# Probability-weighted sums over eight TensorE array places instead of four, with the order of one iteration changed to match

## What was changed

- The two rows s of a pair are now summed apart. Head h of row s writes column half (h + s) % 2 and bank 2s + h // 2 of four banks, so that eight consecutive matmuls lie on eight places. The banks of the output projection hold the sums of row 1 for that while, so the sums wait for `y_kept` of the pair before.
- For row 1 the heads then lie swapped in their pairs on the partitions; a copy of w_out with its halves of 64 partitions exchanged, made by four DMAs, is used for that row.
- TensorE's iteration becomes v(t), scores(t), output projection(t-2), q(t+1), sums(t-1), k(t+1). ScalarE takes exponents and q before the high part of the sums; VectorE masks and finds maxima before it adds the residual, and makes the low part between the two divisions.
- Each row of x and k has margins of its own, so that the tokens need no wrap around the pair; `xT` is read in two pieces of 256. The last two pairs' sums stay on four places.

```diff
+        ps_oy = psum("ps_oy", [P, KH + TOGETHER, RING])
+        ps_o, ps_y = ps_oy[:, 0:KH], ps_oy[:, KH:KH + TOGETHER]
...
+        def o_by_rows(t):
+            if t == LAST - 1:
+                return ps_o, heads_out(t)[:, 0], heads_out(t)[:, 1]
+            hi, lo = (oT[:, part].rearrange("p k (s q) -> p s k q", s=TOGETHER) for part in range(2))
+            return ps_oy[:, :, 0:SEQ].rearrange("p (s k) q -> p s k q", s=TOGETHER), hi, lo
...
+            def turn_over_w_out():
+                sp.wait_ge(wo_high_made, 1)
+                sp.wait_ge(wo_split, 1)
+                for src, dst in ((wo_hi, wo_hi_other), (wo_lo, wo_lo_other)):
+                    sp.dma_start(dst[0:D].bitcast(F32), src[D:2 * D].bitcast(F32)).then_inc(wo_other_in, 16)
+                    sp.dma_start(dst[D:2 * D].bitcast(F32), src[0:D].bitcast(F32)).then_inc(wo_other_in, 16)
...
+            ROW_KEYS = (*range(0, HB, 2), *range(1, HB, 2))
+            def weigh(o, t, s, m, h, c, opens=True, closes=True):
+                lanes = slice(QB * h, QB * (h + 1))
+                probs = probT[lanes, t % 2, HB * KB * s:HB * KB * (s + 1)]
+                return mm(window(o[D * c:D * (c + 1)], (QB * (m - 1)) % SEQ, 2 * QB),
+                          v_sb[lanes, t % 2, HB * s + m], window(probs, (KB * m - QB) % (HB * KB), KB),
+                          start=opens and m == ROW_KEYS[0], stop=closes and m == ROW_KEYS[-1])
+            def weigh_rows(t):
+                pe.wait_ge(p_turned, TOGETHER * (t + 1))
+                if t >= 1:
+                    pe.wait_ge(y_kept, TOGETHER * t)
+                for m in ROW_KEYS:
+                    for s in range(TOGETHER):
+                        for h in range(HEADS):
+                            last = weigh(ps_oy[:, KH * s + h // 2, 0:SEQ], t, s, m, h, (h + s) % 2)
+                last.then_inc(o_done, 1)
...
             for t in range(LAST):
                 project_v(t)
+                scores(t)
                 if t >= 2:
                     project_out(t - 2)
-                scores(t)
+                project_q(t + 1)
                 if t >= 1:
-                    weigh_pair(t - 1)
-                project_q(t + 1)
+                    weigh_rows(t - 1)
                 project_k(t + 1)
... (ScalarE, for t >= 2; for t = 1 q comes before the exponents)
-                o_high(t - 1)
+                    for s in range(TOGETHER):
+                        exponent(t, s)
+                    for m in range(KH):
+                        keep_q(t + 1, m)
+                o_high(t - 1)
                 for m in range(KH):
                     keep_k(t + 1, m)
... (VectorE)
                 turn_v(t)
-                if t >= 2:
-                    keep_y(t - 2)
                 if t == 0:
                     lower_by_rows(t)
                 else:
                     mask_scores(t)
                     find_peaks(t)
+                if t >= 2:
+                    keep_y(t - 2)
+                divide_exps(t, 0)
                 if t >= 1:
                     o_low(t - 1)
-                for s in range(TOGETHER):
-                    divide_exps(t, s)
+                divide_exps(t, 1)
```

More of the change, by code:

```diff
@@ L68, in banded_attention @@
     HALO = BAND
-    LINE = 16
+    TOKENS, KEYS = slice(HALO, HALO + SEQ), slice(0, SEQ)
     GS = C // GROUPS
@@ L188, in quad @@
             return stat_ring[:, n % SLOTS, C * start:C * (start + TT)]
-        xT = sb("xT", [P, 2, 2, KH, HALO + RING + LINE], F32R)
+        xT = sb("xT", [P, 2, 2, KH, TOGETHER, HALO + SEQ], F32R)
         q_apart = sb("q_apart", [P, KH, NB, 2, QB])
-        k_sb = sb("k_sb", [P, KH, RING])
+        k_sb = sb("k_sb", [P, KH, HALO + RING + HALO])
         score = sb("score", [P, NB, KB])
@@ L199, in banded_attention @@
         x_centred = sb("x_centred", [P, KH, RING])
+        wo_hi_other = sb("wo_hi_other", [P, KH, C], F32R)
+        wo_lo_other = sb("wo_lo_other", [P, KH, C], F32R)
         ring = psum("ring", [P, 2 * KH, RING])
-        ps_o = psum("ps_o", [P, KH, RING])
-        ps_y = psum("ps_y", [P, TOGETHER, RING])
+        ps_oy = psum("ps_oy", [P, KH + TOGETHER, RING])
+        ps_o, ps_y = ps_oy[:, 0:KH], ps_oy[:, KH:KH + TOGETHER]
         ps_bias = ps_y[:, 0, 0:C]
@@ L248, in banded_attention @@
         wo_split = sem("wo_split")
+        wo_other_in = sem("wo_other_in")
         bq_made = sem("bq_made")
@@ L267, in banded_attention @@
         v_turned = sem("v_turned")
+        margins_cleared = sem("margins_cleared")
         apart_cleared = sem("apart_cleared")
@@ L310, in last_weighed @@
             return (ring[:, QV], ps_o)[s][:, :, 0:SEQ]
+        def o_by_rows(t):
[3 more added lines that the diff above has]
+            return ps_oy[:, :, 0:SEQ].rearrange("p (s k) q -> p s k q", s=TOGETHER), hi, lo
         def heads_out(t):
-            return xT[:, 0, :, :, HALO:HALO + RING] if t == LAST - 1 else oT[:]
+            spare = xT[:, 0].rearrange("p h k s c -> p h k (s c)")
+            return spare[:, :, :, 0:RING] if t == LAST - 1 else oT[:]
         def projected(t, u, n):
@@ L407, in store @@
                 sp.dma_start(out_pairs[:, t], residual_of(t)).then_inc(y_out, 16)
+            def turn_over_w_out():
[4 more added lines that the diff above has]
+                    sp.dma_start(dst[D:2 * D].bitcast(F32), src[0:D].bitcast(F32)).then_inc(wo_other_in, 16)
             for t in range(LAST):
                 load_residual(t)
+                if t == 1:
+                    turn_over_w_out()
                 if t == LAST - 1:
@@ L533, in three, with by_rows @@
                 return mm(o, l_lo, r_hi, start=False, stop=k == KH - 1)
+            def by_rows(ap):
+                return ap.rearrange("p (s c) -> p s c", s=TOGETHER)
             def turned_product(t, bank, m, tokens):
@@ L538, in turned_product @@
                 for k in range(KH):
-                    last = three(ring[:, bank], w_hi[:, k, cols], w_lo[:, k, cols],
-                                 xT[:, h, 0, k, tokens], xT[:, h, 1, k, tokens], k)
+                    last = three(by_rows(ring[:, bank]), w_hi[:, k, cols], w_lo[:, k, cols],
+                                 xT[:, h, 0, k, :, tokens], xT[:, h, 1, k, :, tokens], k)
                 return last
@@ L546, in part @@
                 def part(keys, w, h, start=False, done=None):
-                    tokens = slice(0, RING) if keys else slice(HALO, HALO + RING)
                     for k in range(KH):
@@ L554, in part @@
                             cols = slice(C * keys + P * m, C * keys + P * (m + 1))
-                            last = mm(ring[:, KH * keys + m], w[:, k, cols], xT[:, 0, h, k, tokens],
+                            last = mm(by_rows(ring[:, KH * keys + m]), w[:, k, cols], xT[:, 0, h, k, :, TOKENS],
                                       start=start and k == 0, stop=done is not None and k == KH - 1)
@@ L561, in project_first @@
                 pe.wait_ge(w_high_made[1], KH)
-                pe.wait_ge(first_wrapped[0], 1)
                 part(1, w_hi, 0, start=True)
@@ L569, in project_first @@
                 part(0, w_hi, 1, done=q_done)
-                pe.wait_ge(first_wrapped[1], 1)
                 part(1, w_hi, 1, done=k_done)
@@ L578, in project_q @@
                 for m in tiles:
-                    turned_product(t, QV.start + m, m, slice(HALO, HALO + RING)).then_inc(q_done, 1)
+                    turned_product(t, QV.start + m, m, TOKENS).then_inc(q_done, 1)
             def project_k(t, tiles=range(KH)):
@@ L587, in project_k @@
                 for m in tiles:
-                    turned_product(t, KS.start + m, KH + m, slice(0, RING)).then_inc(k_done, 1)
+                    turned_product(t, KS.start + m, KH + m, TOKENS).then_inc(k_done, 1)
             def project_v(t, tiles=range(KH)):
@@ L592, in project_v @@
                     pe.wait_ge(w_made, 3)
+                    for h in range(2):
+                        pe.wait_ge(first_wrapped[h], 1)
                 if t >= 2:
@@ L601, in project_v @@
                         pe.wait_ge(q_kept, m + 1)
-                    last = turned_product(t, QV.start + m, 2 * KH + m, slice(0, RING))
+                    last = turned_product(t, QV.start + m, 2 * KH + m, KEYS)
                 if tiles[-1] == KH - 1:
@@ L618, in scores @@
                 pe.wait_ge(k_kept, KH * (t + 1))
+                if t == 0:
+                    pe.wait_ge(margins_cleared, 1)
                 if t == LAST:
@@ L621, in scores @@
                 for n in range(NB):
+                    first = KB * (n % HB)
                     for m in range(KH):
[L623 to L626, removed]
+                        last = mm(ring[2 * QB * m:2 * QB * (m + 1), KS.start + n // HB, first:first + KB],
+                                  q_apart[:, m, n].rearrange("p e i -> p (e i)"),
+                                  k_sb[:, m, QB * n:QB * n + KB])
@@ L627, in scores @@
                 last.then_inc(s_done, 1)
```

(80 more changed lines are left out.)

## What the kernel has to compute

```
_gn(v, G=32):  (v - mean) / sqrt(var + 1e-5)   per image and group of 8 channels
qkv  = x2 @ w_in.T + b_in                      x2: rows of 256 tokens, 256 channels
s    = einsum('bhid,bhjd->bhij', q, k) / sqrt(64);  s[|i-j| > 16] = -inf
attn = softmax(s);  o = einsum('bhij,bhjd->bhid', attn, v)
y    = o @ w_out.T + b_out
out  = x + y
```

## The kernel as it stood

| what | value |
|---|---|
| time, median of 3 (lowest to highest) | 373.51 us (372.95 to 374.44) |
| span of the profiled execution, slowest core (all cores) | 371.3 us (369.2 to 371.3) |
| busy PE / PEld / DVE / ACT / POOL | 84 / 72 / 74 / 55 / 39 % of the span |
| chain that ended last, by engine | PE 64%, DMA 16%, issue 8%, DVE 5% |
| chain, largest lines | PE ring 44%, DMA stat_ring 11%, PE ps_y 11%, PE ps_o 8% |
| granted TensorE clock from about 140 us on | 0.9 or more of full in every slice |

### Profiler output for the unedited kernel

The page is one execution under the profiler, slowest core; times in us unless marked ns, Lnnn a source line. Parts: engine busy times, 40 slices in busy tenths (PEclk is TensorE's granted clock), DMA queues, the critical chain, the costliest instruction groups (busy, mean ns, idle before and its releaser), DMA issues.

```text
span 371.3 us, 11063 instructions; the slowest of 8 cores (369.2 to 371.3 us)
## 1 busy us (share of the span) xinstructions
PE 311.0 (84%) x4370; PEld 265.6 (72%) x4370; DVE 275.7 (74%) x522; ACT 202.7 (55%) x425; POOL 144.1 (39%) x111
## 2 busy tenths in 40 slices
PE   0086635137979999999999999999999999999997
PEld 0074434125967778988889888898888988889886
DVE  0097668599777898877686876868768687788895
ACT  0099999698437556365362643626346173460660
POOL 1010010010013997827447283562936639253011
PEclk9999975556798999999999999999999999999999
DMA  7999999999980310404133040441404314061006
GB/s 188 324 342 362 342 332 346 316 331 333 333 264 19 101 58 2 104 14 116 45 72 98 20 116 25 93 90 28 115 4 114 77 42 114 3 171 56 7 4 171
DMA packets 23075, 52.82 MB, mean 142 GB/s; under 512 B 1136, under 2 KB 18288, under 8 KB 22256
## 3 DMA queue, kind: packets, MB, share of 16 engines
q1 hardware_dynamic: 23024, 52.12, 46.8%
HBM read 43.72 MB, written 8.39 MB: 140 GB/s over the span
## 4 chain that ended last, share of the span: by engine, by line
PE 64%; DMA 16%; issue 8%; DVE 5%; SPq 3%; ACT 3%; DVEq 0%; ACTq 0%
PE ring L436 44%; DMA stat_ring<-in_x_rest 11%; PE ps_y L436 11%; PE ps_o L436 8%; DMA unit_mine<-in_unit 5%; SPq L387 3%; PE ring L453 1%; ACT x_raw L752 1%; ACT w_lo L768 1%; DVE prob L1208 1%; DVE v_sb L1169 1%; DVE total L1204 1%; DVE probT L1215 0%; DVE peak L1133 0%; DVE score L1128 0%
## 5 line engine op out<-in xcount | busy, mean ns | idle before, releaser
L436 PE MATMUL ring<-xT,w_hi 128*128 128x512 f32 x384 | 122.5, 403 | 0.2 <-DVE v_sb L1169 0.2
L436 PEld LDWEIGHTS ring<-xT,w_hi 128*128 128x128 f32 x384 | 70.1, 189 | 20.9 <-issue 4.8
L1025 DVE BATCH_NORM_STATS2 lane_stat<-stat_ring 128x6 f32<-128x256 f32 (+1 forms) x214 | 60.1, 365 | 33.0 <-DMA stat_ring<-in_x_own 20.3
L436 PE MATMUL ring<-xT,w_lo 128*128 128x512 f32 x192 | 75.0, 397 | 0.0
L956 POOL TENSOR_TENSOR xT<-x_centred,xT 128x1024 fp32r<-128x1024 f32 x15 | 35.9, 2396 | 79.7 <-ACT xT L793 79.1
L848 ACT ACTIVATE oT<-ps_o 128x1024 fp32r<-128x1024 f32 x14 | 14.4, 1028 | 81.3 <-PE ps_o L436 81.3
L952 POOL TENSOR_SCALAR x_centred<-x_raw,neg_mean 128x512 f32<-128x512 f32 x30 | 54.7, 1830 | 5.6 <-DVE xT L1099 5.6
L819 ACT ACTIVATE q_apart<-ring,bq 64x512 f32<-64x512 f32 x62 | 42.1, 681 | 2.1 <-PE ring L436 1.4
L453 PE MATMUL ring<-unit_mine,stat_ring 128*128 128x128 f32 x128 | 20.9, 301 | 25.9 <-DMA unit_mine<-in_unit 18.8
L436 PE MATMUL ps_y<-wo_hi,oT 128*128 128x256 f32 x224 | 42.6, 282 | 0.0
L436 PEld LDWEIGHTS ring<-xT,w_lo 128*128 128x128 f32 x192 | 36.1, 188 | 8.8 <-issue 0.3
(11 more groups left out here) (123 smaller groups left out, 449.7 us busy)
## 6 DMA issues: line engine op xcount, KB each, us to landing
stat_ring<-in_x_rest SPq DMA_DIRECT2D x3, 4096.0 KB, 24.3
stat_ring<-in_x_own SPq DMA_DIRECT2D x2, 4096.0 KB, 22.6
x_raw<-in_x_own SPq DMA_DIRECT2D x16, 512.0 KB, 6.3
out<-x_raw SPq DMA_DIRECT2D x13, 512.0 KB
stat_ring<-in_x_rest SPq DMA_DIRECT2D x3, 2048.0 KB, 22.2
stat_ring<-in_x_rest SPq DMA_DIRECT2D x12, 512.0 KB, 22.5
out<-x_raw SPq DMA_DIRECT2D x5, 256.0 KB
w_in<-in_w_in_t SPq DMA_DIRECT2D x1, 512.0 KB, 13.7
```

Of the source, the lines that this page charges most:

```text
L436: return pe.matmul(o, l, r, start=start, stop=stop)
L1025: last = dve.bn_stats(lane_stat[:, u, g].rearrange("p e s -> p (e s)"), slot(piece)[:, :, first:first + GS])
```

## Expected

TensorE was taken to bound the stage of pairs, its sums bound by places. 373.5 - 11.2 (0.8 in each of 14 iterations) - 0.7 (first sums' wait) + 1.3 (residual wait) gave about 363 us, range 359.5 to 367.5.

## Timing with the edit

The edit cost 11.1% of the run time.

| | before | after |
|---|---|---|
| time, median (lowest to highest), 4 runs each, same chip | 373.23 us (372.21 to 374.44) | 414.78 us (413.69 to 417.06) |
| ratio, with its 95% interval | | 1.111 (1.106 to 1.117) |
| span of the profiled execution | 371.3 us | 412.7 us |

A forecast was written before the change was run, and what follows sets the result against it.

The forecast's parts named there:

- the end of the lowering: VectorE's lowering ends at 6.15 us, residual additions near 7.7, TensorE arrives after 7.8; 0.1 us per iteration taken off, 1.3 in all.
- the rate, one matmul every 8 ns: In the weighted sums on eight places: an instruction every 8 ns, now 16, which no row shows.
- bound by their places and not by issue: Weighted sums on TensorE: 0.063 us per instruction and place, so eight places take 1.01 us, a saving of 1.01.
- one more change of array shape: TensorE's new order: four changes of array shape per iteration instead of three, the extra one put at 0.2 us.
- The 0.7 us wait of the first sums for the transposed probabilities: At the first sums: this wait goes, saving 0.7 us of the total.
- A net 0.7 per iteration: Stage of pairs: 0.8 us saved in each of 14 iterations, less 0.1 us for the sums' wait for the residual addition.
- TensorE bounds the stage of pairs: Stage of pairs: the chain of waits runs through TensorE without a gap, 15.67 us per iteration, weighted sums 2.02.
- The strongest way to be slower: Sums: eight places overlap no more than four, the extra shape change costs 0.2 us fourteen times, 376 us; chance of slower 0.05.

## Review

### Why the prediction was wrong

**The outcome.** The prediction was 363 us, 3% faster; measured were 414.78 us, 11% slower, ratio 1.111 (1.106 to 1.117). Two new losses made it so: the weighted sums waited for VectorE, which GpSimd had held up (about 1.4 us in 12 of 14 iterations), and TensorE stood still behind the sums (1.3 to 2.7 us in 10 of 14), depending on where its blocks of instructions end. The first stood in the sum at 0.1 us per iteration, the second not at all. With GpSimd's bias addition cut to 8 of 256 channels the changed kernel took 388.3 us, 24.6 us less than the 412.9 that the changed kernel would take on that chip; with 128 TensorE instructions added ahead of the stage of pairs 385.3 us, 27.6 less; with both 365.2 us, 47.7 less and a ratio of 0.982 (0.978 to 0.986) to the kernel before. The two overlap by 24.6 + 27.6 - 47.7 = 4.5 us, and with both out no wait of TensorE is left in an iteration.

**The step that failed first: the end of the lowering.** The prediction saw that the sums would have to wait for the residual addition, and priced that at 0.1 us per iteration, 1.3 us in all (14 times 0.1 is 1.4). It let VectorE mask, find maxima and lower the scores in the same time as before, so that the residual addition would end just as TensorE came to the sums. The lengths were taken over from the old order and with them an unspoken condition: that GpSimd was then doing something harmless. GpSimd's work hangs on the end of v, since ScalarE makes the high part of x only then. The new order pulls the scores, and all that VectorE does with them, 2.9 us forward against v. Before, GpSimd's bias addition ran just ahead of the lowering, as the timeline of an iteration of the kernel before shows (its lowering began at 250.14):

```profile
246.71 2.36 POOL L943 TENSOR_TENSOR x_raw<-x_raw,b_out 128x1024 f32<-128x1024 f32 x1
249.05 3.73 POOL L952 TENSOR_SCALAR x_centred<-x_raw,neg_mean 128x512 f32<-128x512 f32 x2
```

In the changed kernel that addition ran from 247.33 to 249.73 and the lowering began at 247.81, was held until the addition had ended, and took 3.07 us for 1.29. The sums then waited about 1.4 us for the residual addition in 12 of the iterations, 16.8 us together. With the bias addition cut to 8 of 256 channels the wait was gone. The trace of the kernel before already had one such meeting, in an iteration whose lowering came early:

```profile
140.01 2.41 POOL L943 TENSOR_TENSOR x_raw<-x_raw,b_out 128x1024 f32<-128x1024 f32 x1
...
141.24 2.33 DVE L1140 TENSOR_TENSOR score<-score,peak 128x512 f32<-128x512 f32 x2
```

The Trainium skill, SBUF — State Buffer, section SBUF: two separate sides, calls the ports that VectorE and GpSimd share an exclusive lock, taken for a whole instruction by the one that starts first, and counts among its users a VectorE operation with two SBUF inputs, against a GpSimd operation that reads SBUF. The trace agrees for GpSimd operations on two SBUF tensors: the lowering, with two SBUF inputs, was held by 1.78 us, while the mask with one input in PSUM took 1.23 us beside a GpSimd operation of the same kind. It does not agree for GpSimd's operation on one SBUF tensor (L952 above): that started first, at 249.05, and the two lowerings from 250.14 on still took 1.29 us; it was GpSimd's second such operation that took 2.19 us in place of 1.57. There the measurement decides.

**The step that was not there: the supply of instructions.** The prediction named the rate, one matmul every 8 ns (with its weight load, two instructions), as a price that no row showed, and left it out of the sum. The sums are 256 TensorE instructions, now in 1.5 us. In 10 of the 14 iterations TensorE stood still 1.3 to 2.7 us within or soon behind them, waiting for nothing the trace shows, 19.9 us in all. The profile's instruction queue moved 35 packets and 0.57 MB, 16 KB each, for about 8,700 TensorE instructions, some 250 per packet. In the iteration whose sums began at 252.2 us such a packet fell between 253.1 and 255 us, and the stall ended at 255.96. This list of transfers is of that stretch; its columns are queue, packets, MB and share of the DMA engines:

```profile
q1 hardware_dynamic: 512, 0.51, 88.4%
q8 instruction: 1, 0.02, 4.7%
```

Shifting the blocks by half a block (128 instructions) took all stalls away; shifting by a whole block (256) brought them back and the kernel took 420.8 us. So what decides is where a block ends against the sums. In all ten stalled iterations of the slowest core a packet of this queue began 1.0 to 1.8 us after the sums had (up to 3.0 us on the other cores); with the blocks shifted by half none began within 2 us of their start on the slowest core, and no core had a stall. The residual's transfers, which fill the same DMA engines to 88% in that stretch, do not make the stall by themselves: over the 3.5 us from the start of the sums these engines were busy to 0.68 in the iteration at 252.2 us, and to 0.65 to 0.71 in those at 334.5, 351.1 and 367.7 us, where the packet came over 4 us after the start of the sums and TensorE did not stall. Whether they lengthen the stall is open, and so is when the block was asked for, which the trace does not show. The Trainium skill, Runtime: NRT & Kernel Launch, section Instruction fetch mechanics, states refills of 16 KiB or 256 instructions, with the cost of a crossing mostly hidden. The packets agree in size; the cost was not hidden here, 19.9 us, and the measurement decides.

**The clock.** Behind five of those stalls TensorE ran for a time at the lower of its two levels, 1.2 GHz: the granted clock was 0.54 over 256.0 to 259.4 us, after 1.00 (2.4 GHz) over the 4.4 us before. These stretches come to 17 us between 218 and 321 us, and I estimate from that a loss of at most half of it, 8.5 us. With the blocks shifted by half there is none in that time, and the mean over 200 to 330 us is 1.00 in place of 0.93. The stalls and the clock make 19.9 + 8.5 = 28.4 us, near the 27.6 that the shift gave. With the bias addition cut and the stalls left in, 10 us at the lower level remained; so that cut gave back up to 3.5 us of the clock beside the 16.8 us of waits. A wait of 1.9 us for the lowering at 130 us went as well; the last 2 to 3 of its 24.6 us were not followed up.

**The terms that were in the sum.** The prediction held that the sums were bound by their places and not by issue, and gave them 1.01 us on eight places, half of 2.02; with both losses out they took 1.52, a gain of 0.50 per iteration and not 1.01. It charged 0.2 us for one more change of array shape; with both losses out and four places, in the new order, the iteration took 15.65 us, as before (15.67), so no net charge came of the new order. The 0.7 us wait of the first sums for the transposed probabilities, which was to go, is gone from the trace; no run priced it by itself. A net 0.7 per iteration was forecast and 0.50 came out. Against the same kernel with four places, 371.7 us, eight places gave 365.2 us: 6.5 us, 0.47 in each of 14 iterations. So places did bound the sums on four of them, but not down to half the time: on eight, something else set 11.9 ns for a load and its matmul, and the gain was put twice too large. That the forecast sum comes near what was left with both losses out, 2.8% against 1.8% faster, is partly luck: per iteration it had 0.5 us too much gain and 0.3 us too much cost.

**What held.** That TensorE bounds the stage of pairs and that a shorter sum comes through (6.5 us of 14 times 0.50) was right, but only once nothing else stops it.

**The range and the chances.** The strongest way to be slower was put at 376 us, eight places that do not overlap. That did not happen; what happened was not among the cases, and a chance of 0.05 for slower left almost no room for what else can go wrong when the order of TensorE, ScalarE and VectorE is changed together with slack near zero.

### What to carry to other kernels

When a change moves one engine's work against another's, check each of the moved operations against what GpSimd does at its new time, not only against its semaphores: look for an operation of VectorE that somewhere in the trace took longer than its fellows, and see what ran beside it. After putting in a burst of small matmuls, look for waits of TensorE on issue behind it and for packets of the instruction queue at that time; if both are there, try a shift by half a block with idle instructions in a stage that waits for transfers anyway, which here was worth 27.6 us. Measure a rearrangement with the gain switched off (here four places in the new order), since it tells the price of the order from the worth of the idea.

### What the runs showed of the hardware

- A lowering with two SBUF inputs, 0.69 us alone, was held until a 2.40 us GpSimd addition of two SBUF tensors had ended; the pair took 3.07 us in place of 1.29. Masking out of PSUM was not held (1.23 us), nor was a lowering that began while GpSimd worked on one SBUF tensor (1.29 us the pair).
- Weight loads and matmuls of 32x64 places went at 1.52 us / 128 = 11.9 ns a pair on eight places, against 2.02 / 128 = 15.8 on four. The Trainium skill, TensorE: Matmul & The Clock Gate, section Measured speedup vs the span model, puts the issue of a tile at about 4 ns; with a load and a matmul a pair I estimate 8 ns from it. Here it was 11.9, and what limits it there was not found.
- TensorE can stall 1.3 to 2.7 us without a semaphore, by the position of the code alone: 128 instructions ahead took every such stall away and 27.6 us of the time, with the waits for VectorE unchanged at 16.8 us, and 256 gave no gain.
